# One stage in place of norm and router in four mixtures of experts

**Profile.** How to read it: one execution, slowest core, us unless ns; L and a number is a source line. 1 busy time by engine, 2 the same in 40 slices (tenths; PEclk the granted TensorE clock), 3 DMA queues, 4 the chain that set the end, 5 groups by cost and what they waited for, 6 DMA issues and landing times. The chain is left out here.

```text
span 811.3 us, 11259 instructions; the slowest of 8 cores (795.7 to 811.3 us)
## 1 busy us (share of the span) xinstructions
PE 675.2 (83%) x3623; PEld 436.1 (54%) x3623; DVE 516.4 (64%) x1128; ACT 344.4 (42%) x724; POOL 198.8 (25%) x237
## 2 busy tenths in 40 slices
PE   7799986589999789875797799869999876687797
PEld 5577764233333468662454789622334365554786
DVE  2499985588870248676982588559883123584476
ACT  3255544005657245413464355410366613174454
POOL 2256612001012013178900355201000000500122
PEclk9899998789999799997699899979999977799899
DMA  4432002310100022234400344383210003200142
GB/s 104 110 127 91 27 0 82 84 46 1 45 2 1 1 58 60 75 99 136 127 10 19 92 132 117 89 134 39 49 50 2 20 0 105 69 2 0 51 89 79
DMA packets 53025, 49.16 MB, mean 61 GB/s; under 512 B 27711, under 2 KB 44671, under 8 KB 52583
## 3 DMA queue, kind: packets, MB, share of 16 engines
q1 hardware_dynamic: 44543, 46.38, 21.6%
q10 hardware_dynamic: 8424, 2.07, 1.5%
HBM read 43.82 MB, written 3.04 MB: 58 GB/s over the span
## 5 line engine op out<-in xcount | busy, mean ns | idle before, releaser
L1844 DVE TENSOR_REDUCE a1x_maxima<-a1x_bank 128x1 f32<-128x512 f32 (+3 forms) x128 | 68.4, 585 | 22.0 <-PE a1x_bank L1694 15.3
L1880 ACT ACTIVATE a1x_probs<-a1x_e_bank 128x1024 f32<-128x1024 f32 (+3 forms) x64 | 52.1, 865 | 65.9 <-PE a1x_e_bank L1766 65.3
L1844 DVE TENSOR_REDUCE b1x_maxima<-b1x_bank 128x1 f32<-128x512 f32 x96 | 59.9, 685 | 14.0 <-PE b1x_bank L1694 13.7
L1880 ACT ACTIVATE b1x_probs<-b1x_e_bank 128x1024 f32<-128x1024 f32 x48 | 46.4, 1022 | 46.7 <-PE b1x_e_bank L1766 46.6
L1694 PE MATMUL a1x_bank<-a1a_k_slot,a1a_q_slot 72*128 72x512 bf16 (+3 forms) x128 | 43.9, 366 | 1.8 <-DVE a1x_maxima L1844 1.4
L1654 POOL TENSOR_SCALAR_AFFINE_SELECT a1x_probs<-a1x_probs 128x256 f32<-128x256 f32 x32 | 12.9, 406 | 106.7 <-ACT a1x_probs L1880 106.2
L738 POOL TENSOR_TENSOR g2w_qkv_low<-g2w_win_qkv_w,g2w_qkv_high 128x256 fp32r<-128x256 f32 x8 | 5.7, 728 | 132.1 <-ACT g2w_qkv_high L789 132.1
L658 ACT ACTIVATE f1e_high<-f1e_hidden 128x512 fp32r<-128x512 f32 x36 | 22.8, 633 | 35.7 <-DVE f1e_hidden L678 35.5
L1694 PE MATMUL b1x_bank<-b1a_k_slot,b1a_q_slot 72*128 72x512 bf16 x96 | 37.3, 402 | 0.0
L312 ACT ACT_TABLE_LOAD x8 | 10.3, 1283 | 59.8 <-PEq L59 59.8
L1766 PE MATMUL a1x_e_bank<-a1a_q_slot,a1a_k_slot 75*128 75x512 bf16 (+3 forms) x128 | 32.0, 340 | 2.1 <-ACT a1x_probs L1880 1.8
(11 more groups left out here) (540 smaller groups left out, 1861.6 us busy)
## 6 DMA issues: line engine op xcount, KB each, us to landing
g_w_raw<-in_win_experts SPq DMA_DIRECT2D x32, 192.0 KB, 2.4
g1e_share<-scratch_combine SPq DMA_DIRECT2D x32, 192.0 KB, 3.1
f1e_share<-scratch_combine SPq DMA_DIRECT2D x9, 512.0 KB, 4.4
g2e_share<-scratch_combine SPq DMA_DIRECT2D x32, 128.0 KB, 4.2
f_w_raw<-in_moe_w SPq DMA_DIRECT2D x9, 384.0 KB, 3.2
a1a_k_slot<-scratch_causal_k_parts SPq DMA_DIRECT2D x12, 192.0 KB
f2e_share<-scratch_combine SPq DMA_DIRECT2D x9, 256.0 KB, 4.6
b1x_window<-scratch_bias_table SPq DMA_DIRECT2D x6, 320.0 KB, 4.2
```

Of the source, the lines that this page charges most:

```text
L1844: dve.tensor_reduce(maxima[:, k0 // NC, col:col + 1], from_bank[:, 0:width], AX, ALU.max).then_inc(taken, 1)
L1880: act.activation(probs[u % 2][:, 2 * pair:2 * pair + 2, 0:width], e_bank[pair][:, :, 0:width], ACT.Exp, scale=scale).then_inc(exp_done, 1)
```

**Timings so far.**

| | f1 | f2 | g1 | g2 |
|---|---|---|---|---|
| end of the norm's last product on VectorE, us | 16.02 | 285.18 | 447.30 | 753.18 |
| first operation of the choice on VectorE | 19.52 | 286.76 | 449.31 | 754.34 |
| exponential's table load on ScalarE ends | 18.98 | 287.60 | 449.61 | 755.39 |
| chosen weights complete (VectorE) | 26.97 | 291.16 | 455.58 | 757.66 |
| transposes begin (TensorE) | 27.02 | 291.21 | 455.63 | 758.64 |
| their store issued | 28.95 | 292.46 | 456.68 | 759.56 |
| experts' stage: first share issued | 31.17 | 294.40 | 458.83 | 761.47 |
| first multiplication by a share | 38.21 | 299.00 | 463.16 | 765.34 |
| idle time of TensorE before the first product into y | 2.96 | - | 1.56 | 2.04 |

**Task.**

```python
# blocks 1 and 3: x = x + 0.5 * _L0_ffn_ref(_layernorm(x), ...)
scores = jax.nn.softmax(xt @ gate_w.T, axis=-1)
biased = scores + gate_bias
_, indices = jax.lax.top_k(biased, 2)
weights = jnp.take_along_axis(scores, indices, axis=1)
combine = (jax.nn.one_hot(indices, 8) * weights[..., None]).sum(axis=1)
for e in range(8):
    y = y + _mlp(xt, w1[e], w2[e], w3[e]) * combine[:, e:e + 1]
z = _mlp(xt, sw1, sw2, sw3)          # silu(x @ w1.T) * (x @ w3.T) @ w2.T
# blocks 4 and 6, behind the window attention
h2 = _rmsnorm(x, ffn_norm_w)
topv, topi = jax.lax.top_k(h2 @ gate_w + gate_b, 4)
gw = jax.nn.softmax(topv, axis=-1)
combine = jnp.zeros((N, 32)).at[jnp.arange(N)[:, None], topi].add(gw)
# for each of 32 experts: acc + ce[:, None] * (silu(g) * u @ wd)
```

**Change tried.**

`feature_norm` and `router` become `norm_router`, one stage. Centring, squares, powers and the spread of the inverse deviation go as before, two chunks in flight; the logits of a chunk are computed once the chunk is scaled, with those of chunk n-2 placed behind the spread of chunk n-1 on TensorE. The high parts are made by ScalarE chunk by chunk behind all deviations. The low parts move from GpSimd to VectorE, behind the choice. GpSimd cuts its share of the experts' weights at the stage's opening; in g1 it cuts 27 experts' weights in the attention where it cut 24 there and 3 in the router. The wait for the store of the chosen weights moves from the end of the router to SyncE's first place in the experts' stage; the transposed weights live in `Tokens`, which outlives the stage.

```diff
--- before.py
+++ after.py
@@ -373,41 +373,53 @@
 class Tokens:
 
 
-    def __init__(self, phase, width):
+    def __init__(self, phase, width, E, with_shared):
         self.width = width
         self.high, self.low = phase.sb("h_high", [128, width], F32R), phase.sb("h_low", [128, width], F32R)
+        self.combine_T = phase.sb("combine_T", [E, width])
+        self.ones = phase.sb("ones", [1, width]) if with_shared else None
+        self.stored, self.stores = phase.sem("combine_stored"), 2 if with_shared else 1
 
 
 
 SMALLEST = 2.0 ** -126
 
 
-def router(nc, tag, sbuf, h, tokens, split, gate, bias, combine_dram, E, K, softmax_first, cuts):
-
-
+def norm_router(nc, tag, sbuf, src, h, tokens, split, gate, bias, combine_dram, E, K, softmax_first, cuts,
+                center=True, weight=None, early=None):
 
 
     width = tokens.width
+    per_chunk = max(1, width // (4 * 128))
+    C = per_chunk * 128
+    nch = width // C
     NT = width // 128
     groups = [range(t, min(t + 4, NT)) for t in range(0, NT, 4)]
     pieces = [slice(at, min(at + NC, width)) for at in range(0, width, NC)]
     with Phase(nc, tag) as p:
+        first = [p.ps(f"first{s}") for s in range(2)]
+        power = [p.ps(f"power{s}", [128, per_chunk]) for s in range(2)]
+        spread = [p.ps(f"spread{s}", [128, C]) for s in range(2)]
         logits = p.ps("logits", [128, NT, E])
-        turned = [p.ps(f"turned{n}") for n in range(len(groups))]
         idle = p.ps("idle", [128, 128])
...
         logits_done, vec, exp_done = p.sem("logits_done"), p.sem("vec"), p.sem("exp_done")
...
+        held = h if center else src
 
         def over_experts(t):
             return t.unsqueeze(2).to_broadcast([128, NT, E])
@@ -417,14 +429,60 @@
 
         @block.tensor
         def _(pe):
-            for t in range(NT):
-                mm = pe.matmul(logits[:, t, :], h[:, chunk(t, 128)], gate[:, 0:E], start=True, stop=True)
-            mm.then_inc(logits_done, 1)
-
             def keep_busy(products):
                 for _ in range(products):
                     pe.matmul(idle[:], sbuf["mean_w"][:], sbuf["ident"][:], start=True, stop=True)
 
+            def centre(n):
+                if n >= 2:
+                    pe.wait_ge(kept, n - 1)
+                pe.matmul(first[n % 2][:, 0:C], sbuf["centre_w"][:], src[:, chunk(n, C)], start=True,
+                          stop=True).then_inc(centre_done, 1)
+
+            def powers(n):
+                pe.wait_ge(squared, n + 1)
+                if n >= 2:
+                    pe.wait_ge(dev_done, n - 1)
+                for t in range(per_chunk):
+                    mm = pe.matmul(power[n % 2][:, t:t + 1], square[:, chunk(n * per_chunk + t, 128)],
+                                   sbuf["mean_w"][:, 0:1], start=True, stop=True)
+                mm.then_inc(power_done, 1)
+
+            def widen(n):
+                pe.wait_ge(inv_done, n + 1)
+                if n >= 2:
+                    pe.wait_ge(scaled, n - 1)
+                for t in range(per_chunk):
+                    column = inv[:, n * per_chunk + t:n * per_chunk + t + 1]
+                    mm = pe.matmul(spread[n % 2][:, chunk(t, 128)], column.to_broadcast([128, 128]),
+                                   sbuf["ident"][:], start=True, stop=True, skip_group_check=True)
+                mm.then_inc(spread_done, 1)
+
+            def route(n):
+                pe.wait_ge(scaled, n + 1)
+                for t in range(n * per_chunk, (n + 1) * per_chunk):
+                    mm = pe.matmul(logits[:, t, :], h[:, chunk(t, 128)], gate[:, 0:E], start=True, stop=True,
+                                   skip_group_check=True)
+                mm.then_inc(logits_done, 1)
+
+            if center:
+                centre(0)
+                centre(1)
+                keep_busy(4)
+            else:
+                keep_busy(9)
+            for n in range(nch):
+                powers(n)
+                if center and n + 2 < nch:
+                    centre(n + 2)
+                if n >= 1:
+                    widen(n - 1)
+                if n >= 2:
+                    route(n - 2)
+            widen(nch - 1)
+            route(nch - 2)
+            keep_busy(2)
+            route(nch - 1)
 
             tops = 5 if softmax_first else 1
             for steps_done, products in [(1, 4), (tops, 2), (tops + NT, 3), (tops + 2 * NT, 2)]:
@@ -433,14 +491,34 @@
             pe.wait_ge(combine_done, 1)
             for n, group in enumerate(groups):
                 for t in group:
-                    mm = pe.transpose(turned[n][0:E, chunk(t % 4, 128)], combine[:, t, :], sbuf["ident"][:])
+                    mm = pe.transpose(first[n][0:E, chunk(t % 4, 128)], combine[:, t, :], sbuf["ident"][:])
                 mm.then_inc(turned_done, 1)
             keep_busy(9)
 
         @block.scalar
         def _(act):
-            for piece in pieces:
-                act.activation(tokens.high[:, piece], h[:, piece], ACT.Copy).then_inc(high_done, 1)
+            def squares(n):
+                if center:
+                    act.wait_ge(centre_done, n + 1)
+                act.activation(square[:, chunk(n, C)], first[n % 2][:, 0:C] if center else src[:, chunk(n, C)],
+                               ACT.Square).then_inc(squared, 1)
+
+            def deviations(n):
+                act.wait_ge(power_done, n + 1)
+                act.activation(dev[:, chunk(n, per_chunk)], power[n % 2][:], ACT.Sqrt, bias=sbuf["eps"][:, 0:1]
+                               ).then_inc(dev_done, 1)
+
+            act.activation(primer[:], sbuf["mean_w"][:, 0:1], ACT.Sqrt, bias=sbuf["eps"][:, 0:1]
+                           ).then_inc(primed, 1)
+            squares(0)
+            squares(1)
+            for n in range(nch):
+                deviations(n)
+                if n + 2 < nch:
+                    squares(n + 2)
+            for n in range(nch):
+                act.wait_ge(scaled, n + 1)
+                act.activation(tokens.high[:, chunk(n, C)], h[:, chunk(n, C)], ACT.Copy).then_inc(high_done, 1)
             act.wait_ge(shifted, 1)
             if softmax_first:
                 act.activation(scores[:], biased[:], ACT.Exp).then_inc(exp_done, 1)
@@ -451,10 +529,50 @@
             for n, group in enumerate(groups):
                 act.wait_ge(turned_done, n + 1)
                 at = slice(group[0] * 128, group[-1] * 128 + 128)
-                act.activation(combine_T[:, at], turned[n][0:E, 0:128 * len(group)], ACT.Copy).then_inc(copied, 1)
+                act.activation(tokens.combine_T[:, at], first[n][0:E, 0:128 * len(group)], ACT.Copy
+                               ).then_inc(copied, 1)
+            act.wait_ge(primed, 1)
+
+        def lows(dve):
+            dve.wait_ge(scaled, nch)
+            dve.wait_ge(high_done, nch)
+            for piece in pieces:
+                dve.tensor_tensor(tokens.low[:, piece], h[:, piece], tokens.high[:, piece],
+                                  ALU.subtract).then_inc(low_done, 1)
+            dve.wait_ge(low_done, len(pieces))
 
         @block.vector
         def _(dve):
+            def keep(n):
+                if center and n < nch:
+                    dve.wait_ge(squared, n + 1)
+                    dve.tensor_copy(h[:, chunk(n, C)], first[n % 2][:, 0:C]).then_inc(kept, 1)
+
+            def inverse(n):
+                dve.wait_ge(dev_done, n + 1)
+                dve.reciprocal(inv[:, chunk(n, per_chunk)], dev[:, chunk(n, per_chunk)]).then_inc(inv_done, 1)
+
+            def scale(n):
+                at = chunk(n, C)
+                if center:
+                    dve.wait_ge(kept, n + 1)
+                dve.wait_ge(spread_done, n + 1)
+                if weight is None:
+                    dve.tensor_tensor(h[:, at], held[:, at], spread[n % 2][:], ALU.mult).then_inc(scaled, 1)
+                else:
+                    dve.scalar_tensor_tensor(out=h[:, at], in0=held[:, at], scalar=weight,
+                                             in1=spread[n % 2][:], op0=ALU.mult, op1=ALU.mult
+                                             ).then_inc(scaled, 1)
+
+            keep(0)
+            keep(1)
+            for n in range(nch + 1):
+                if n < nch:
+                    inverse(n)
+                keep(n + 2)
+                if n >= 1:
+                    scale(n - 1)
+
             count = [0]
 
             def done(instruction):
@@ -463,7 +581,7 @@
                 instruction.then_inc(vec, 1)
                 dve.wait_ge(vec, count[0])
 
-            dve.wait_ge(logits_done, 1)
+            dve.wait_ge(logits_done, nch)
             if softmax_first:
                 done(dve.tensor_reduce(col[:], logits[:], AX, ALU.max))
                 dve.tensor_tensor(biased[:], logits[:], over_experts(col[:]),
@@ -491,6 +609,7 @@
                                            over_experts(placef[:, :, k]), ALU.is_equal))
```

(52 more changed lines are left out.)

**Estimate beforehand.** TensorE was taken to bound the experts' stages, with gains only in four serial chains before them: 3.9 + 2.2 + 1.1 + 1.2 = 8.4 us, less 2 for the clock, leaving 6.5: 807.0 us, 8 times in 10 between 802.5 and 812.0.

**Effect.** The edit saved 1.3% of the run time.

The changed kernel takes 805.54 us (median of six runs) against 813.62 us for the kernel before; the ratio is 0.9871, with a 95% interval of 0.9829 to 0.9913, so it is faster by about 10.5 us (7 to 14). The ratios and intervals, here and in the experiments, leave out runs in a slow state of the chip, as two of these six were (842.50 and 851.03 us), while the medians count them. The profiled execution took 805.93 us, with spans of 784.9 to 804.2 us (795.7 to 811.3 before). The medians of the eight spans are 794.1 and 805.6 us.

A forecast was written before the change was run, and what follows sets the result against it.

The forecast's parts named there:

- the gain in the choice of the third mixture: Third mixture's router: five GpSimd-stretched operations cost 2.4 us, but transposes can come only 1.1 us earlier.
- the clock: Before the first down product: TensorE waits about 2 us longer, clock may fall in second and third mixtures; 2 us off.
- the time from store to first share: Router's end to experts' stage: both transfers stay in series, 1.91 us from store to share; opening early gives 0.3 us per mixture.
- Stretched steps of the choice: Routers' choice: GpSimd's work lengthens VectorE steps, 2.2 us in the first mixture, 2.4 in the third, none in the others.
- Idle products hold the transposes in the third mixture once the choice is shorter: Third mixture's router: TensorE's idle products last 4.87 us from the first choice step, so transposes come only 1.1 us earlier.
- Logits chunk by chunk: Norm's end to choice: VectorE's idle gap shrinks, saving 1.3, 0.7, 1.4 and 0.5 us in the four mixtures, 3.9 in all.
- Early opening: Experts' stage opening during the store: gate and up products run sooner but wait longer for the share; 0.3 us per mixture, 1.2 in all.

**Why the prediction was right, and where its steps missed.**

The forecast was 807.0 us; the median was 805.54. Measured by the ratio the change saved 10.5 us, which is 803.1 us, where 6.5 were forecast (the forecast's own terms give 8.4 - 2 = 6.4). The direction and the range held, the latter near its lower end of 802.5, but three terms were clearly off, all to the same side: the gain in the choice of the third mixture, the clock, and the time from store to first share.

**Main cause.** The largest step of the gain is that GpSimd no longer cuts experts' weights during the choice. The changed kernel with GpSimd's work put back took 0.9943 of the time before, and without that edit 0.9871, so this part is about 0.7%, 6 us of the 10.5, once norm and router are one stage; the two intervals (0.9894 to 0.9992 and 0.9829 to 0.9913) overlap a little, but the profiles of all cores say the same: from norm to TensorE's first product into y the four mixtures sum to 83.4 us with it put back and to 75.3 without. In the third mixture (384 tokens, 32 experts) it made the way from the norm to TensorE's first product into y 4.2 us shorter (20.8 to 16.6). The kernel before with only three more weights cut in the attention, one number changed, took 0.9950 of its time, about as much as merging norm and router alone (0.9947): the order in which the parts are added decides their sizes. Within GpSimd's work it is the cuts: with the tokens' low parts alone given back to it, the kernel stayed at 0.9864. In the third mixture these low parts run beside an addition and maxima that they do not stretch.

**Stretched steps of the choice: right, and its mechanism shown.** In the kernel before, an operation of VectorE on 128x96 numbers in SBUF took 1.04 us beside GpSimd's cut and 0.26 without it. With the cuts back a copy of three numbers per partition, which has one input only, took 0.93 us (0.17 alone). By the Trainium skill, page "SBUF — State Buffer", section "Who interferes with whom", VectorE and GpSimd share one pair of ports, a VectorE instruction with two SBUF inputs contends with a GpSimd instruction that reads SBUF, and where the two contend the one that issues first holds the pair for its whole instruction. These traces agree: two-input steps that began just behind a GpSimd operation of 0.99 to 1.01 us lasted 1.04 to 1.07 us, one behind an operation of 0.53 us lasted 0.55, and an addition with one input in PSUM kept its 0.26 us.

**"Idle products hold the transposes in the third mixture once the choice is shorter": true of the old structure, false of the new.** The forecast gave this mixture only 1.1 of the 2.4 us of stretching, since the idle products last 4.87 us. In the kernel before they held nothing: TensorE waited for the choice. With three more weights cut in the attention and no other change, that is what happened: the choice got 2.8 us shorter and 1.3 of it was lost in a new wait for the transposes, with idle products of up to 5.03 us (the two cores that stayed at full clock had no such wait). In the changed kernel the same products took 2.72 us where the clock was full, and held nothing in six of the eight cores. The choice fell from 6.6 to 4.0 us, so this term was 2.6 us and not 1.1.

**The clock: wrong sign.** The forecast took 2 us off because TensorE would wait longer for the first share and the clock would fall. It went the other way, and the wait did not grow either: TensorE's idle time before its first product into y was 1.2, 0.0, 1.2 and 1.2 us before and 1.5, 0.0, 0.4 and 1.2 after (medians of the cores). Before, every core had 3.4 us or more at half clock in the third mixture's norm and router, and six of eight in the fourth's; after, two and one. TensorE had stood idle for 0.9 us or more between norm and router, and longer in waits on stretched steps. With idle products at the end of the norm and in that gap, in the kernel before, no core was at half clock in the second and fourth mixtures, and the fourth's transposes came 1.0 us sooner after the choice; the filling itself delayed the logits by about 0.5 us in three mixtures, so the time stayed (0.9980, interval 0.9944 to 1.0017). It takes both parts: one stage alone left 5.5 us per core at half clock in the third mixture, where TensorE waited up to 3.64 us for VectorE's stretched steps; on core 3 it waited from 443.4 to 447.0 us and the granted clock fell to half at 445.8. A full clock did not come everywhere: in the second mixture five of eight cores were still at half clock for 3.4 us or more with the whole change, though TensorE waited 0.08 us ahead of the first logits there and not 0.91, and why was not found. The better clock also shows behind the routers: from the first to the last product into y the fourth experts' stage took 37.4 us before and 35.9 after. In it, the cores without half clock in the first 20 us had 35.6 and 35.7 before, save one with 39.8 for which no cause was found.

**Between store and first share: missed.** The forecast gave 0.3 us here, for the early opening. In the third mixture store to first share went from 2.8 to 1.7 us; 0.9 us of it also came with three more weights cut in the attention (1.9 us), and share to first multiplication went from 4.1 to 3.3. Two things held the share before, and both went. SyncE issued three loads of weights between the store and the share; in the two cores where these alone stood in the way, the share left 2.15 us after the store (1.9 to 2.1 without the loads), and in three more, where store and loads were slower, after 2.6 to 3.0. In the other three cores it was the idle products behind the transposes, which keep the stage open and took up to 4.05 us with half clock and not 2.17, as here on core 7 of the kernel before:

```profile
445.29 4.05 PE L426 MATMUL g1r_idle<-ident,mean_w 128*128 128x128 f32 x18
...
446.04 0.31 SPq L536 DMA_DIRECT2D scratch_combine<-g1r_combine_T  x1
446.40 1.36 SPq L142 DMA_DIRECT2D g_w_raw<-in_win_experts  x3
449.59 3.94 SPq L589 DMA_DIRECT2D g1e_share<-scratch_combine  x5
```

The loads are issued by 447.76, the idle products end at 449.34 and the share follows 0.25 us later. On this core TensorE had waited 3.62 us for the stretched choice, until 444.68, and the granted clock had fallen to half at 443.2. So the stretched steps of VectorE were followed by a loss behind the choice as well, by way of the clock and of TensorE's own idle products. In all the third mixture gained 4.9 us where 2.8 were forecast.

**Logits chunk by chunk: about the right size in sum, not by mixture.** From the norm's end to the first step of the choice 2.4, 1.1, 0.9 and 0.3 us were saved, 4.6 in all (forecast 3.9). But the norm of the second mixture got 0.7 us longer, as logits now stand between its powers, and its choice 0.3 us longer, as the exponential waits for its table; it gained 0.5 us where 1.0 was forecast. For the first mixture the forecast took 2.2 us of stretching from one core; over the cores its choice got 0.7 us shorter (6.4 to 5.7), and with GpSimd's work put back into the one stage it took 7.2.

**Early opening: right in kind.** For letting the experts' stage open while the chosen weights are still being stored 1.2 us were forecast; with the wait for the store put back at the router's end, store to first share was longer by 0.38, 0.29, 0.23 and 0.08 us, 1.0 us in all, and the time didn't tell (0.9829, interval 0.9742 to 0.9917, against 0.9871). The stage hardly opens early at all: nine idle products behind the transposes occupy TensorE until 0.2 to 0.6 us before the first share can go, and in all mixtures but the first the share left 0.24 us behind the last of them (medians of the cores) and the experts' first product 0.05 us behind the share. Fewer idle products there weren't tried.

**What stays open.** One stage alone gave 4 us of time (0.9947) with 2.4 us up to the first product into y and 2.0 behind it; the parts do not add up, and that the clock joins them is an explanation which no run isolates. Moving GpSimd's whole work in the old structure was not tried, only its three weights in the third mixture. How the half clock of the first mixture, 17 to 25 us in single cores of several runs and nothing in others, arises was not settled; it blurs that mixture's times.

**What to carry to other kernels.**

In a serial chain of small VectorE steps, look at what GpSimd does at that moment: a background job that is free by the share of busy time made 0.2 us steps into 1 us ones, and moving it to an earlier stage where GpSimd idles was the largest step of this change. Moving such work moves its loads as well, so look at what the DMA queue issues between a store and the load that waits on it. Time that idle products take in a chain is not fixed: with half clock the same ones took 4.1 to 5.0 us and not 2.7, and those at a stage's end 4.05 and not 2.17, so read from the granted clock of each core whether they are still hidden, and whether they hold the next stage.

**What the runs showed of the hardware.**

In the fourth mixture of the kernel before, a gap of 0.94 us in TensorE's work ahead of the logits was followed by half clock in six of eight cores (idle products of 4.29 us on core 3); with idle products at the end of the norm and 0.30 us of gap left, in none (2.72 us). The gap alone is not shown to do it. A VectorE step that began just behind a GpSimd cut ended about 0.1 us after it, whether the cut took 1.01 us (step 1.06) or 0.53 (step 0.55). VectorE's maxima, 0.38 us for three, were not stretched by a GpSimd subtraction of 1.00 us that ran beside them.
